# A two-stage gated attention kernel: one write of the level rows per batch, x loaded per batch, projections three batches ahead, FFN weights loaded and turned later

### What is the reference?

```python
# x (16,128,256), ctx (16,128,256), mask (16,1,256), 16 heads
def xattn(target, source, mask):      # target = layernorm(x), channels = 128, length = 256
    q = Wq @ target + bq; k = Wk @ source + bk; v = Wv @ source + bv    # heads of 8 channels
    dot = einsum('bhdt,bhds->bhts', q, k) / sqrt(8)
    m = mask[:, :, :, None] * mask[:, :, None, :]
    dot = m * dot - (1 - m) * 1e6
    return einsum('bhts,bhds->bhdt', softmax(dot) * m, v)
def ffn(x):                           # 16 heads of 16 channels, T = 128
    gate = softmax(x @ W_gate.T); top = one_hot(argmax(gate))
    q, k, v = split(x @ W_qkv.T)
    k1 = einsum('bth,bthd->btd', top, k); v1 = einsum('bth,bthd->btd', top * max(gate), v)
    return softmax(causal(q @ k1.T / 4)) @ v1
x = x + tanh(g_xattn) * xattn(layernorm(x), ctx, mask)
x = x + tanh(g_ffn) * ffn(layernorm(x))
```

### Which lines change?

The six writes of levels per batch (with the k levels and the q levels repeated to give the six pairs) become one write of the six distinct rows; the reads that fill the stack now do the repeating, with six reads for each half instead of one. x is loaded with ctx and mask of its batch, three DMAs on the ring's semaphore. Every step s >= -3 projects batch s+3 only, and the moments of batch s+4 are taken late in the step; SyncE writes the levels of s+3 at the end of step s. The FFN weights are loaded in step 1 and turned in steps 4 to 7, a quarter each, through another bank. In the start, ScalarE and no longer VectorE copies the turned projection weights, and the fills of `v_cols` and `one_rows` are split and moved. Left out of the diff: names of semaphores, their counts, and the same moves in the waits of the other engines.

```diff
@@ -112,7 +112,7 @@
-    pairs = nc.dram_tensor("pairs", (B, 2, NP, DX, 2, HP, C), BF16).ap()
+    levels_x = nc.dram_tensor("levels_x", (B, 2, LEVELS, DX, 2, HP, C), BF16).ap()
     aug_pairs = nc.dram_tensor("aug_pairs", (B, 2, NP, C), BF16).ap()
     qf_levels = nc.dram_tensor("qf_levels", (B, LEVELS, DF, H, T), BF16).ap()
...
@@ -246,8 +246,8 @@
         out_written = sem("out_written")
         MAX_COLS = LEVELS * HP * PT
-        LEVEL_DMAS = len(Q_RUNS) + len(K_RUNS)
-        STACK_DMAS = 2 + 4
+        IN_DMAS = 3
+        STACK_DMAS = 2 * (len(Q_RUNS) + len(K_RUNS) + 2)
         def schedule(cross_step, causal_step):
...
@@ -256,10 +256,7 @@
         def entering(s):
-            if s.c == -1:
-                return [(Batch(2), -6), (Batch(3), 0)]
-            b = s + (3 if s.c < -1 else 4)
-            return [(b, 0)] if live(b) else []
+            return [s + 3] if live(s + 3) else []
         JOIN = B + 1
...
@@ -272,9 +269,13 @@
         def moments_due(s):
-            if s.c >= 0:
-                return [s + 4] if live(s + 4) else []
-            return {-3: [Batch(0), Batch(1)], -2: [Batch(2)], -1: [Batch(3)]}.get(s.c, [])
+            return [s + 4] if live(s + 4) else []
+
+        FFN_WEIGHTS = 4
+
+        def ffn_weights_due(s):
+
+            return s.c - FFN_WEIGHTS if 0 <= s.c - FFN_WEIGHTS < 4 else None
         def live(b):
...
@@ -289,10 +290,10 @@
         @block.sync
         def _(sp):
-            def load_x(first, last, signal):
-                sp.dma_start(xs[:, first:last, :], x[first:last].rearrange("b t c -> t b c")).then_inc(signal, DMA)
-
-            load_x(0, 2, S["x_first"])
+            def load_x(b):
+                sp.dma_start(xs[:, b, :], x[b]).then_inc(in_loaded[b % RING], DMA)
+
+            load_x(0)
             for n, w in enumerate((Wq, Wk, Wv)):
                 sp.dma_start(w_rows[:, n, :], w).then_inc(S["weights_in"], DMA)
...
@@ -300,14 +301,14 @@
             sp.dma_start(mask_all[:, 0, :], mask[0].to_broadcast([P, C])).then_inc(in_loaded[0], DMA)
             sp.dma_start(mask_b[:, :], mask.rearrange("b a c -> (b a) c")).then_inc(S["mask_in"], DMA)
-            sp.dma_start(bv_all[:, :], bv.rearrange("(a n) -> a n", a=1).to_broadcast([P, P])).then_inc(S["bv_in"], DMA)
+            load_x(1)
             sp.dma_start(mask_rows[:, :], mask.rearrange("b a (t p) -> (b a t) p", p=P)).then_inc(S["maskrow_in"], DMA)
             for n, v in enumerate((g_xattn, g_ffn)):
                 sp.dma_start(gates_in[:, n:n + 1], v.rearrange("(a n) -> a n", a=1).to_broadcast([P, 1]))\
                     .then_inc(S["gates_in"], DMA)
             sp.dma_start(ctx[:, 1, :], ctx_in[1]).then_inc(in_loaded[1], DMA)
             sp.dma_start(mask_all[:, 1, :], mask[1].to_broadcast([P, C])).then_inc(in_loaded[1], DMA)
-            load_x(2, 4, S["x_second"])
+            sp.dma_start(bv_all[:, :], bv.rearrange("(a n) -> a n", a=1).to_broadcast([P, P])).then_inc(S["bv_in"], DMA)
...
@@ -331,31 +332,34 @@
                 sp.dma_start(mask_all[:, b.slot(RING), :], mask[b.index].to_broadcast([P, C]))\
                     .then_inc(in_loaded[b.slot(RING)], DMA)
+                load_x(b.index)
             def write_levels(b):
                 if not live(b):
                     return
                 sp.wait_ge(S["qk_low"], b.times(1, 1))
-                for pair, level, n in Q_RUNS:
-                    sp.dma_start(pairs[b.index][0, pair:pair + n].rearrange("n d r h c -> (d r h) n c"),
-                                 qk_levels[:, b.slot(), 0, level:level + n, :]).then_inc(levels_out[b.slot()], DMA)
-                for pair, level, n in K_RUNS:
-                    sp.dma_start(pairs[b.index][1, pair:pair + n].rearrange("n d r h c -> (d r h) n c"),
-                                 qk_levels[:, b.slot(), 1, level:level + 1, :].to_broadcast([P, n, C]))\
-                        .then_inc(levels_out[b.slot()], DMA)
+                sp.dma_start(levels_x[b.index].rearrange("s l d r h c -> (d r h) (s l) c"),
+                             qk_levels[:, b.slot()].rearrange("p s l c -> p (s l) c")).then_inc(levels_out[b.slot()], DMA)
             def load_stack(b):
                 if not live(b):
                     return
-                sp.wait_ge(levels_out[b.slot()], b.uses(LEVEL_DMAS * DMA, LEVEL_DMAS * DMA))
-                if b.c == 0:
-                    sp.wait_ge(S["aug_written"], 2 * LEVELS * DMA)
+                sp.wait_ge(levels_out[b.slot()], b.uses(DMA, DMA))
                 for par in range(2):
                     first = par * HALF
-                    sp.dma_start(stacks[first:first + NP * DX, b.slot(RING)].rearrange("p s h c -> p s (h c)"),
-                                 pairs[b.index][:, :, :, par].rearrange("s n d h c -> (n d) s (h c)"))\
-                        .then_inc(stack_in[b.slot()], DMA)
+                    for pair, level, n in Q_RUNS:
+                        sp.dma_start(stacks[first + pair * DX:first + (pair + n) * DX, b.slot(RING), 0]
+                                     .rearrange("p h c -> p (h c)"),
+                                     levels_x[b.index][0, level:level + n, :, par].rearrange("l d h c -> (l d) (h c)"))\
+                            .then_inc(stack_in[b.slot()], DMA)
+                    for pair, level, n in K_RUNS:
+                        sp.dma_start(stacks[first + pair * DX:first + (pair + n) * DX, b.slot(RING), 1]
+                                     .rearrange("p h c -> p (h c)"),
+                                     levels_x[b.index][1, level, :, par].rearrange("d h c -> d (h c)").unsqueeze(0)
+                                     .to_broadcast([n, DX, HP * C])).then_inc(stack_in[b.slot()], DMA)
+                    if b.c == 0 and par == 0:
+                        sp.wait_ge(S["aug_written"], 2 * LEVELS * DMA)
                     first += NP * DX
                     for side in range(2):
...
@@ -373,18 +377,14 @@
             def cross_step(s):
-                load_max(s)
-                if s.c < 0:
-                    write_levels(s + 3)
+                if s.c >= 0:
+                    load_max(s)
+                    load_stack(s + 2)
+                load_inputs(s + 5)
+                write_levels(s + 3)
+                if s.c < -1:
                     load_stack(s + 3)
-                elif s.c > 0:
-                    load_stack(s + 2)
-                if s.c >= 0:
-                    write_levels(s + 3)
-                load_inputs(s + 5)
-                if s.c == -2:
-                    load_x(4, B, S["x_rest"])
-                if s.c == -1:
+                if s.c == 1:
                     sp.dma_start(wqkv_rows[:, :, :], W_qkv.rearrange("(n p) c -> p n c", p=P)).then_inc(S["qkv_in"], DMA)
                     sp.dma_start(wgate_rows[:, :], W_gate).then_inc(S["qkv_in"], DMA)
...
@@ -474,16 +473,18 @@
             def cross_step(s):
-                for b in moments_due(s):
-                    inverse_std(rstd[:, b.slot(), :], S["norm_stats"], S["rstd_ready"], b)
                 if s.c == -3:
-                    fill_values()
+                    inverse_std(rstd[:, 0, :], S["norm_stats"], S["rstd_ready"], Batch(0))
+                    nc.gpsimd.memset(one_rows[:, :], 1.0).then_inc(S["fill_ready"], 1)
+                    fill_values(0, V_RING // 2)
+                if s.c == -2:
+                    fill_values(V_RING // 2, V_RING)
                 if s.c == -1:
                     fill_causal()
-                for new, _ in entering(s):
+                for new in entering(s):
                     levels = qk_levels[:, new.slot()]
                     pool.wait_ge(S["qk_copied"], new.times(2, 2))
-                    pool.wait_ge(in_loaded[new.slot(RING)], new.uses(2 * DMA, 2 * DMA, RING))
+                    pool.wait_ge(in_loaded[new.slot(RING)], new.uses(IN_DMAS * DMA, IN_DMAS * DMA, RING))
                     nc.gpsimd.tensor_tensor(qk_f[:, :, :], qk_raw[:, :, :],
                                             mask_all[:, new.slot(RING), :].unsqueeze(1).to_broadcast([P, 2, C]),
...
@@ -658,17 +661,20 @@
                 last.then_inc(S["attnT_mm"], 1)
-            def turn_ffn_weights():
-
-                pe.wait_ge(S["qkv_in"], 2 * DMA)
-                for part, bank in enumerate((bank_exp[0], bank_exp[1], BANK_PV)):
+            def turn_ffn_weights(s, part):
+
+                if part == 0:
+                    pe.wait_ge(S["qkv_in"], 2 * DMA)
+                pe.wait_ge(S["x_updated"], s.c - 1)
+                if part < 3:
                     for c in range(PT):
                         for t in range(PT):
-                            last = nc.tensor.transpose(psum[:, bank, c * C + t * P:c * C + (t + 1) * P],
+                            last = nc.tensor.transpose(psum[:, BANK_D, c * C + t * P:c * C + (t + 1) * P],
                                                        wqkv_rows[:, part * PT + t, c * P:(c + 1) * P], ident[:, :])
-                for c in range(PT):
```

(104 more changed lines are left out.)

### What does the profiler show before the change?

The page is one execution under the profiler, slowest core; times in us unless marked ns, Lnnn a source line. Parts: engine busy times, 40 slices in busy tenths (PEclk is TensorE's granted clock), DMA queues, the critical chain, the costliest instruction groups (busy, mean ns, idle before and its releaser), DMA issues.

```text
span 480.6 us, 9285 instructions
## 1 busy us (share of the span) xinstructions
PE 381.6 (79%) x3206; PEld 178.7 (37%) x3206; DVE 363.9 (76%) x939; ACT 267.2 (56%) x620; POOL 171.5 (36%) x298
## 2 busy tenths in 40 slices
PE   3335459889888899888987779987999989989865
PEld 2222033334333334333432233444445445445431
DVE  7214719899989997899988872267999999999951
ACT  2301126787768785778766756454555555545432
POOL 6823304342334332333210001113555555555433
PEclk9999999999989997899989999799999999999965
DMA  3389850775446753477535302202233233223200
GB/s 113 112 164 194 163 157 1 164 147 122 119 109 163 164 131 83 118 165 150 116 82 111 71 4 51 50 1 52 51 94 93 62 90 94 63 70 100 79 14 32
DMA packets 61792, 47.06 MB, mean 98 GB/s; under 512 B 19784, under 2 KB 57114, under 8 KB 61746
## 3 DMA queue, kind: packets, MB, share of 16 engines
q1 hardware_dynamic: 61746, 46.47, 41.3%
HBM read 27.84 MB, written 17.92 MB: 95 GB/s over the span
## 4 chain that ended last, share of the span: by engine, by line
PE 38%; DVE 27%; ACT 9%; DMA 9%; issue 7%; POOL 5%; SPq 4%; POOLq 0%; DVEq 0%; ACTq 0%
PE psum L633 10%; DVE neg_max_f L1168 8%; PE psum L592 8%; DMA stacks<-aug_pairs 5%; ACT probs L860 3%; PE psum L618 3%; POOL qk_rest L491 3%; ACT qk_levels L830 3%; DVE kv_one L1235 3%; PE psum L650 2%; DVE kv_sel L1229 2%; DVE neg_max L1068 2%; PE psum L573 2%; DVE kf_rows L1140 2%; DMA wgate_rows<-in_L_ffn_W_gate 2%
## 5 line engine op out<-in xcount | busy, mean ns | idle before, releaser
L1068 DVE TENSOR_REDUCE neg_max<-psum 128x2 f32<-128x512 f32 x256 | 166.4, 684 | 53.7 <-PE psum L592 52.8
L860 ACT ACTIVATE probs<-psum 128x512 f32<-128x512 f32 x256 | 144.6, 595 | 44.7 <-PE psum L618 42.1
L592 PE MATMUL psum<-stacks 54*128 54x256 bf16 x512 | 97.2, 295 | 33.3 <-DMA stacks<-aug_pairs 22.6
L618 PE MATMUL psum<-stacks 57*128 57x256 bf16 x512 | 95.2, 284 | 0.7
L633 PE MATMUL psum<-probs,v_cols 128*32 128x256 f32 x1024 | 85.4, 407 | 6.5 <-ACT pv_out L830 6.5
L592 PEld LDWEIGHTS psum<-stacks 54*128 54x128 bf16 x512 | 33.0, 97 | 101.2 <-DVE neg_max L1068 48.4
L1168 DVE TENSOR_REDUCE neg_max_f<-psum 128x4 f32<-128x512 f32 x64 | 43.6, 688 | 11.5 <-PE psum L764 11.5
L487 POOL TENSOR_TENSOR qk_f<-qk_raw,mask_all 128x512 f32<-128x512 f32 x16 | 20.3, 1269 | 85.1 <-ACT qk_raw L830 82.4
L521 POOL TENSOR_SCALAR_AFFINE_SELECT probs_f<-probs_f 128x512 f32<-128x512 f32 x64 | 40.8, 649 | 23.2 <-ACT probs_f L926 20.4
L926 ACT ACTIVATE probs_f<-psum 128x512 f32<-128x512 f32 x64 | 36.3, 595 | 6.3 <-PE psum L779 5.2
L830 ACT ACTIVATE qk_raw<-psum,bias_col 128x256 f32<-128x256 f32 x32 | 14.7, 470 | 37.9 <-PE psum L574 37.9
(11 more groups left out here) (130 smaller groups left out, 607.6 us busy)
## 6 DMA issues: line engine op xcount, KB each, us to landing
stacks<-pairs SPq DMA_DIRECT2D x32, 384.0 KB
pairs<-qk_levels SPq DMA_DIRECT2D x32, 192.0 KB, 4.6
pairs<-qk_levels SPq DMA_DIRECT2D x32, 128.0 KB, 4.6
qf_levels<-qf_lev SPq DMA_DIRECT2D x32, 96.0 KB, 1.9
qf_stack<-qf_levels SPq DMA_DIRECT2D x16, 192.0 KB, 2.9
ctx<-in_ctx SPq DMA_DIRECT2D x16, 128.0 KB, 4.4
mask_all<-in_mask_Bx1x_fk SPq DMA_DIRECT2D x16, 128.0 KB, 4.3
pairs<-qk_levels SPq DMA_DIRECT2D x32, 64.0 KB, 4.7
```

The lines of the kernel that those rows point to most:

```text
L592: last = mm(psum[:, bank_max[b.times(H, h) % len(bank_max)], t * C:(t + 1) * C], stacks[first:first + MAX_X, b.slot(RING), 0, h // 2, t * ...
L618: last = mm(psum[:, bank_exp[h % 2], t * C:(t + 1) * C], stacks[first:first + ROWS_X, b.slot(RING), 1, h // 2, t * P:(t + 1) * P], stacks[ ...
L860: nc.scalar.activation(probs[:, quad % 2, j, :], psum[:, bank_exp[e % 2], :], ACT.Exp)\
L1068: v.tensor_reduce(out=neg_max[:, nxt.slot(), h % 2, h // 2 * PT:(h // 2 + 1) * PT], in_=psum[:, bank_max[nxt.times(H, h) % len(bank_max)], ...
```

### How fast was the old version?

| what | value |
|---|---|
| time, median of 3 | 483.17 us (480.37 to 483.8) |
| profiled execution: its own time, its span | 482.32 us, 480.6 us |
| PE busy / VectorE / ScalarE / GpSimd | 381.6 / 363.9 / 267.2 / 171.5 us |
| DMA queue 1: bytes, share of 16 engines | 46.47 MB, 41.3% |
| 0 to 60 us: PE busy per 10 us | 3.16, 5.56, 0.00, 5.78, 6.04, 4.14 |
| 150 to 200 us: PE, VectorE, ScalarE busy | 43.52, 44.29, 36.54 us |
| mean granted TensorE clock | 0.951 of full |

### What happened to the run time?

Run time went up by 9.2%.

The changed kernel takes 525.97 us (522.16 to 529.42) against 481.77 us of the kernel before, measured on the same chip: ratio 1.0916, 95% interval 1.0819 to 1.1012. It is 44 us slower.

What follows compares the result with a forecast made beforehand. It took settled steps of 14.4 us to keep TensorE and VectorE both about 90% busy, with 19.7 us lost in the start. Its sum was 483.2 - 19 - 2 - 5 + 1 = 458 us, range 447 to 472.

Steps and rivals of the forecast that it cites:

- The start: First 108 us: freeing it of batch 3's input wait, the load of all x and the FFN weights wins 19 us.
- The first stack: Start of the kernel: six write issues become one and half the bytes are written, so it lands 2 us sooner.
- The settled steps: Cross steps of 14.4 us: TensorE's stack wait, about 1 us a step, 11.7 us in all, shrinks; 5 us won.
- The bytes: Cross steps: level writes sharing the DMA engines with the stack read fall from 768 to 384 KB, done earlier.
- The way to the other side: Stack reads in 14 steps: small DMAs fill 16 engines unevenly, 2 us more wait each, about 490 us; slower 0.04.

### Why was the prediction wrong?

The main cause of the 44 us is the serial issue of the sixteen stack reads on SyncE. They stand between the turned maxima and the next step's scores, in a loop that had almost no slack. Per step, the issue grew from 2.2 to 7.5 us, and the stretch from the first stack read to the scores from 8.3 to 12.0 us (medians). Two runs show it from both sides. The kernel before with ten DMAs of 32 bytes a step put in at that place, 3.1 us of issue, took 531.1 instead of 482.9 us. The changed kernel with two level reads instead of twelve, of the same bytes but without the right pairs of levels, took 466.7 instead of 526.0 us.

**The start: nearly right.** The forecast was 19 us won by freeing the start of the wait for a late input, for the load of all x, and for the FFN weights. With the old level path put back into the changed kernel, the maxima of batch 1 are issued 19.0 us earlier (83.0 to 64.0 us). In the changed kernel it was 13.9 us, since there the first stacks came late too.

**The first stack: wrong sign.** It was to land 2 us sooner, on the ground of fewer write issues and half the bytes. That ground held: from the first level write to the first stack read it is 2.9 us instead of 4.4. But the first scores start 4.0 us later (34.40 against 30.41), since the level write is issued at 19.50 us and not at 17.23, and the stretch from the first stack read to the scores is 12 us instead of 9.

**The settled steps: the step that failed.** The prediction set the issue of the sixteen reads, put at 5 us a step, against what fewer bytes would save, and counted the balance as 5 us won over all steps. It took the wait of about 1 us a step as the measure of what the stack could cost. But such a wait, in eleven of fourteen steps, says that the stack hardly ever landed early: whatever delays it further is paid in the step. The chain of waits of the kernel before still ran through TensorE and ScalarE for most of these steps, so the loop from maxima to stack to scores didn't set them alone; the longer issue put it on the chain. Thirteen steps grew by 4.4 us each (14.8 to 19.2 us), 57 us between the maxima of batch 1 and of batch 15. Two parts make up nearly that: 3.7 us more from the first stack read to the scores, and about 0.9 us more from the scores to the maxima (4.8 to 5.7 us in the mean), where TensorE's clock is low. The size of the issue was too small as well. Sixteen issues at 0.31 us came to 5 us, but they took 7.5 us: the reads that repeat a level three times and twice cost 0.72 and 0.65 us, plain ones of as many rows 0.45 and 0.34 us.

**The bytes were worth little.** With the schedule of the changed kernel and as many stack reads, six level writes took 474.5 us and one write of half the bytes 466.7 us, 7.8 us less. With the single small write and two big level reads, TensorE's waits for the stack between the maxima of batch 1 and 15 were still 15.2 us, against 11.7 before. The traffic of the writes had not been what held the stack up.

**A cost that the prediction did not have: TensorE's clock.** After a wait of about 5 us TensorE runs at a granted clock of 0.50, 1.2 GHz, until its maxima are turned (read behind the waits at 97 and 117 us), and that stretch is part of the loop. The Trainium skill, in "TensorE: Matmul & The Clock Gate", "Part 1: The HAM clock gate", names this as well: after idling the engine starts at 1.2 GHz. The trace agrees, with 0.50 in the 5.5 us behind the wait. TensorE was busy 26.7 us longer, all but some 4 us of it for the same matmuls, beside 34.9 us more of waiting. With 40 extra matmuls filling the wait, the clock rose from 0.83 to 0.96 and 10.8 us came back, net of what the filling cost. The clock thus makes a loss larger that the issue started.

**The way to the other side was named, with the wrong mechanism in front.** The prediction gave 490 us and a chance of 0.04 to a late stack, and saw its cause in small reads filling the DMA engines unevenly. The Trainium skill has a rule for this in "DMA: Bandwidth & Descriptors", section "Why a DMA increments its semaphore by 16 and not by 1": a copy uses the largest number of engines up to 16 that divides the outer dimensions of both sides. No run here shows single DMA engines, and the loss needs no such effect. An uneven load should show as a late landing behind the last issue, but the changed kernel's scores start 4.4 us behind it, and those of the kernel before 6.0 us. Issue alone, with reads of 48 rows and ten tiny DMAs in front, 5.2 us in all, gave steps of 18.7 us, against 19.2 with sixteen reads in 7.5 us.

**What the rest of the change is worth.** With the level path undone, the kernel takes 474.5 us against 480.9, 1.4% less (0.7% to 2.1%). Of the 19 us won in the start, 15 are given back in the steps, 16.2 us each and not 15.1. The trace shows the scores 6.9 us behind the last stack issue instead of 6.0, and a granted clock of 0.91 against 0.95. The level writes that now stand ahead of the stack reads aren't needed for it: with one small write in their place the scores come 6.9 us behind the last issue too, and the steps are 15.9 us. What both kernels share is that ctx, the mask and now x too are loaded right behind the stack reads. Whether that is the cause wasn't tried.

### What carries over to other kernels?

Before trading bytes for DMA issues, find out whether the issuing engine stands on the chain that closes the loop: if nearly every step waits for the same DMA, however briefly, there is next to no slack, and extra issue is paid in every step (3.1 us of it made a step 3.6 us longer). Price a DMA by its issue on its engine (0.25 to 0.72 us here) as well as by its bytes, and put the repeating of rows where nobody waits for it, which was the write here. A wait of about 5 us on TensorE cost more than itself here, since what followed it ran at half the clock.

### What did the runs show of the hardware that was not expected?

- A DMA of 32 bytes costs SyncE almost as much as one of 96 rows of 4 KB: ten of 32 bytes took 3.09 us, one big read 0.31 to 0.43 us. A read that repeats a level three times took 0.72 us.
- With sixteen reads a stack, the scores started 4.4 us (median) behind the last issue; with two big and four small reads, all else as in the changed kernel, 6.9 us. The bytes issued first were already under way, so 5.3 us more of issue cost less than 5.3 us.
- Under sixteen small issues the DMA engines were 23% busy at 71 GB/s in 88 to 97 us, and 64% busy at 180 GB/s in the 5.5 us behind it, when ctx, mask and x follow.
- The granted clock fell to 0.50 at the end of 5.5 us in which TensorE was busy for 0.94 us. In the kernel before, a stretch of 3.7 us with 1.88 us of work left it at 1.00.
- ScalarE paid for eight DMA issues with an idle gap of 5.41 us between two exponentials, part of it a wait for the levels to land.
